# Reordering the first beats of a gated cross-attention kernel, and normalising the second stage's first two tiles inside the first stage

## The edit

At the start: VectorE applies the norm of batch 0 right after it has bounded the queries, ahead of the key bias and the query scales; of the constant tiles it fills VA ahead of the beats and KE (with three memsets and a cast) only at beat 8 of step -2; TensorE does the small query-bound product ahead of the first source projection; eleven loads of small vectors are issued by SyncE behind the weights and no longer by ScalarE, and ScalarE's tanh of the gates, which waits for them, moves from ahead of all beats to beat 7 of step -2.

At the seam: the tile part's XA takes the space of KE and its XN that of VA. SyncE loads x1's first two tiles into XA at the end of step 8. VectorE measures both in beat 0 of step 9, ahead of that beat's `layers` call; GpSimd takes the roots, VectorE the shifts, and ScalarE normalises tile 0 into XN in beat 3. The tile part then begins without the load and the statistics of tiles 0 and 1; ScalarE normalises tile 1 right after the copies of the first context transposes.

```diff
-        KE = sb("KE", [P, 2, PAIRS, 2, LAND], F16)
-        VA = sb("VA", [P, 3, HEADS, 32])
+        KE = XA[:].rearrange("p a n -> p (a n)").bitcast(F16).rearrange("p (a h e k) -> p a h e k", a=2, h=PAIRS, e=2)
+        VA = XNV[:].rearrange("p (a h d) -> p a h d", a=3, h=HEADS)
...
+            def first_tiles():                                     # SyncE, end of step BATCH
+                sp.wait_ge(xr_in, 16 * BATCH)
+                for e in range(2):
+                    sp.wait_ge(ps_full[e], BEATS * BATCH)
+                for i in range(2):
+                    sp.dma_start(XA[:, i, :], x1.rearrange("b d n -> (b d) n")[P * i:P * (i + 1), :]).then_inc(xr_in, 16)
...
+            with nc.allow_non_contiguous_dma(reason="small vectors of parameters, once"):
+                for dst, src in VECTORS:
+                    sp.dma_start(dst, src).then_inc(vectors_in, 16)      # SyncE; was ScalarE
...
             column_sums()                                          # TensorE
+            query_bound()
             for s in STEPS:
                 for k in range(BEATS):
                     if s == -2 and k == 2:
-                        query_bound()
-                    elif s == -2 and k == 3:
                         pe.wait_ge(eye_in, 16)
                         value_bias()
...
+                if s == BATCH + 1 and k == 3:                      # ScalarE
+                    act.wait_ge(aggr, (CH + 1) * (BATCH + 1) + 1)
+                    nc.scalar.activation(XNV[:, 0:N], XA[:, 0, :], ACT.Identity, bias=EARLY[:, 0, 3:4], scale=EARLY[:, 0, 2:3]).then_inc(rstd, 1)
...
-            act.wait_ge(vectors_in, 16 * len(VECTORS))
-            nc.scalar.activation(GATE[:], GRAW[:], ACT.Tanh).then_inc(gates, 1)
             for s in STEPS:
                 for k in range(BEATS):
                     beat(s, k)
+                    if s == -2 and k == 7:
+                        act.wait_ge(vectors_in, 16 * len(VECTORS))
+                        nc.scalar.activation(GATE[:], GRAW[:], ACT.Tanh).then_inc(gates, 1)
...
+            def first_stats():                                     # VectorE
+                dve.wait_ge(xr_in, 16 * (BATCH + 2))
+                dve.wait_ge(aggr, (CH + 1) * BATCH)
+                for i in range(2):
+                    for k in range(2):
+                        nc.vector.bn_stats(ST[:, i, k, :], XA[:, i, k * HALF:(k + 1) * HALF]).then_inc(stats, 1)
+                for i in range(2):
+                    dve.wait_ge(stats, 4 * BATCH + 2 * (i + 1))
+                    nc.vector.memset(PACE[:, i:i + 1], 0.0)
+                    nc.vector.bn_aggr(EARLY[:, i, 0:2], ST[:, i, :, :].rearrange("p k s -> p (k s)")).then_inc(aggr, 1)
+                dve.wait_ge(aggr, (CH + 1) * BATCH + CH)
+                nc.vector.tensor_scalar(EARLY[:, :, 2], EARLY[:, :, 1], LN_EPS, None, ALU.add).then_inc(aggr, 1)
...
             def beat(s, k):
                 maxima(*maxima_at(s, k))
+                if s == BATCH + 1 and k == 0:
+                    first_stats()
+                elif s == BATCH + 1 and k == 2:
+                    first_shift()
...
-                if k == 0:
+                if k == 0 and s > -2:
                     norm_apply(s + 2)
...
             norm_aggregate(0)
             bound_queries()
+            norm_apply(0)
             key_bias()
             scale_queries()
+            nc.vector.memset(VA.rearrange("p a h d -> p (a h d)"), 1.0).then_inc(consts, 1)
             for s in STEPS:
                 for k in range(BEATS):
-                    if s == -2 and k == 1:
+                    if s == -2 and k == 2:
                         value_bias()
-                        fill_tiles()
+                    elif s == -2 and k == 8:
+                        fill_keys()
                     beat(s, k)
...
-            load_x(0)                                              # tile part, SyncE
             load_c(0)
...
             exp_c(0)                                               # tile part, ScalarE
-            normed(0)
             high_x(0)
...
                     copy_e(s)
+                if s == 0:
+                    normed(1)
...
-            stats_x(0)                                             # tile part, VectorE
             max_c(0)
-            norm_shift(0, XN_OF)
             low_x(0)
...
-                if s + 1 < TILES:
+                if 1 <= s < TILES - 1:
                     stats_x(s + 1)
```

More of the change, by code:

```diff
@@ L55, in kept_tiles, with attention_phase @@
             "WD": sb("WD", [P, 2, IC, N], F16), "UNIT": sb("UNIT", [P, WEIGHTS]), "GATE": sb("GATE", [P, 4]),
+            "XA": sb("XA", [P, 2, N]), "XNV": sb("XNV", [P, 3 * HEADS * 32]), "EARLY": sb("EARLY", [P, 2, 4]),
             "EYE": sb("EYE", [P, P]), "EYEH": sb("EYEH", [P, P], F16)}
-def attention_phase(nc, IT, WG, WU, WD, UNIT, GATE, EYE, EYEH, x, ctx_t, g_xattn, g_ffn, wq_t, bq, wk_t, bk, proj, wm_p, bm, w1a_t, w1b_t, b1,
+def attention_phase(nc, IT, WG, WU, WD, UNIT, GATE, XA, XNV, EARLY, EYE, EYEH, x, ctx_t, g_xattn, g_ffn, wq_t, bq, wk_t, bk, proj, wm_p, bm, w1a_t, w1b_t, b1,
           bn_gamma, bn_beta, bn_mean, bn_var, w2_t, b2, eye, ident_t, wg_t, wu_t, wd_t, x1):
@@ L289, in keys_for_scores @@
                 sp.wait_ge(k_out, 32 * (b + 1))
-                if b >= 2:
+                if b == 0:
+                    sp.wait_ge(consts, 8)
+                elif b >= 2:
                     for e in range(2):
@@ L394, in _ @@
                 messages_out(s, 6)
+                if s == BATCH:
+                    first_tiles()
         @block.tensor
@@ L678, in _ @@
                     act.dma_start(dst[:], cols(src)).then_inc(qk_bias_in, 16)
-                for dst, src in VECTORS:
-                    act.dma_start(dst, src).then_inc(vectors_in, 16)
             def projected(b, use, i):
@@ L844, in value_bias, with fill_keys @@
                 nc.vector.tensor_copy(VBIAS[:], ps[0][:, 0:D]).then_inc(consts, 1)
-            def fill_tiles():
-                nc.vector.memset(VA[:].rearrange("p a h d -> p (a h d)"), 1.0).then_inc(consts, 1)
-                nc.vector.memset(KE[:].rearrange("p a h e k -> p (a h e k)"), 0.0).then_inc(consts, 1)
+            def fill_keys():
+                nc.vector.memset(KE.rearrange("p a h e k -> p (a h e k)"), 0.0).then_inc(consts, 1)
                 dve.wait_ge(consts, 6)
@@ L1185, in layers, with first_shift @@
                     low_hidden(s - 1, k - 9)
+            def first_stats():
[10 more added lines that the diff above has]
+                nc.vector.tensor_scalar(EARLY[:, :, 2], EARLY[:, :, 1], LN_EPS, None, ALU.add).then_inc(aggr, 1)
+            def first_shift():
+                dve.wait_ge(rstd, BATCH + 1)
+                nc.vector.scalar_tensor_tensor(EARLY[:, :, 3], EARLY[:, :, 0], -1.0, EARLY[:, :, 2], ALU.mult, ALU.mult).then_inc(aggr, 1)
             def beat(s, k):
                 maxima(*maxima_at(s, k))
+                if s == BATCH + 1 and k == 0:
+                    first_stats()
+                elif s == BATCH + 1 and k == 2:
+                    first_shift()
                 if k == BEATS - AHEAD - 1:
                     maxima_parts(s + 1)
-                if k == 0:
+                if k == 0 and s > -2:
                     norm_apply(s + 2)
@@ L1301, in high_xw, with first_roots @@
                     nc.gpsimd.tensor_copy(XW[:, 0, c, :], PASSED[b][:, c, :]).then_inc(xw_high, 1)
+            def first_roots():
+                pool.wait_ge(aggr, (CH + 1) * (BATCH + 1))
+                nc.gpsimd.tensor_tensor(EARLY[:, :, 2], EARLY[:, :, 2], MHALF[:, 0:2], ALU.pow).then_inc(rstd, 1)
             def add_bias(b):
@@ L1347, in beat @@
                     root(s + 3)
+                if s == BATCH + 1 and k == 0:
+                    first_roots()
                 measure = k - LOT_BEAT
@@ L1369, in _, with tile_phase @@
                         pool.wait_ge(bn2, 6)
-def tile_phase(nc, IT, WG, WU, WD, UNIT, GATE, EYE, EYEH, x1, ctx_t, ctx_in, sw_gate, sw_up, sw_down, inv_gate, inv_up, inv_inter, blocks, out):
+def tile_phase(nc, IT, WG, WU, WD, UNIT, GATE, XA, XNV, EARLY, EYE, EYEH, x1, ctx_t, ctx_in, sw_gate, sw_up, sw_down, inv_gate, inv_up, inv_inter, blocks, out):
     with ExitStack() as ctx:
@@ L1385, in tile_phase @@
         MHALF = sb("MHALF", [P, 1]); NMAGIC = sb("NMAGIC", [P, 1]); PMAGIC = sb("PMAGIC", [P, 1])
-        XA = sb("XA", [P, 2, N])
         XB = sb("XB", [P, 2, N])
         OUT = sb("OUT", [P, 2, N])
-        XN = sb("XN", [P, N]); XT = sb("XT", [P, 2, NT, P], F16)
+        XT = sb("XT", [P, 2, NT, P], F16)
         CX = sb("CX", [P, N]); ECX = sb("ECX", [P, N])
@@ L1404, in tile_phase @@
         SC = sb("SC", [P, 3, 3]); RSC = sb("RSC", [P, 3])
+        XN = XNV[:, 0:N]
         def pair(n):
@@ L1435, in tile_phase @@
         XN_OF, A_OF, Q_OF = 0, 1, 2
+        SKIPPED = (2, 0, 0)
         GATE_OF, UP_OF = 0, 1
@@ L1472, in load_x @@
             def load_x(t):
```

(29 more changed lines are left out.)

## What the kernel has to compute

```python
def reference(x, ctx, g_xattn, g_ffn, ...):          # x, ctx: (8, 256, 1024) float32
    x = x + tanh(g_xattn[0]) * xattn0(layernorm(x), ctx, ...)   # stage 1: attention part
    x = x + tanh(g_ffn[0])   * (layernorm(x) @ identity.T)      # stage 2: tile part, from here on
    x = x + tanh(g_xattn[1]) * linear_attention(layernorm(x), ctx, ctx)
    x = x + tanh(g_ffn[1])   * quantised_swiglu(layernorm(x), ...)
    return x

def xattn0(x, source, ...):                          # B=8, D=256, N=1024, 16 heads, landmarks K=128
    q = conv1(x, to_q_w, to_q_b);  k = v = conv1(source, to_k_w, to_k_b) @ proj_k
    prob = softmax(q_h^T k_h / 4)                    # per head, over 128 landmarks
    msg  = conv1(prob @ v_h, merge_w, merge_b)
    h    = relu(batchnorm(conv1(concat([x, msg]), mlp_w1, mlp_b1)))
    return conv1(h, mlp_w2, mlp_b2)
```

## Where the time went without the edit

| what | value |
|---|---|
| time, median of 3 runs (lowest to highest) | 1263.69 us (1262.6 to 1268.91) |
| profiled execution: its own time / its span | 1265.73 us / 1263.9 us |
| PE, DVE, ACT, POOL busy over the span | 84%, 71%, 45%, 26% |
| PE busy in 0 to 58 us | 19.43 us (11.19 + 8.24) |
| PE busy in 731 to 760 us, granted clock | 17.46 us, 0.72 |
| PE busy in 850 to 1180 us, granted clock | 320.04 us of 330, 1.00 |
| start of the tile part (its first load is issued) | 730.46 us |
| first context tile there: load issued; maximum on DVE; exponential on ACT | 730.83; 735.48 for 1.21; 736.78 for 1.15 |

### Its profile

The page is one execution under the profiler, slowest core; times in us unless marked ns, Lnnn a source line. Parts: engine busy times, 40 slices in busy tenths (PEclk is TensorE's granted clock), DMA queues, the critical chain, the costliest instruction groups (busy, mean ns, idle before and its releaser), DMA issues. The chain is left out here.

```text
span 1263.9 us, 16429 instructions
## 1 busy us (share of the span) xinstructions
PE 1066.6 (84%) x5888; PEld 551.2 (44%) x5888; DVE 896.2 (71%) x1708; ACT 562.8 (45%) x814; POOL 325.1 (26%) x281
## 2 busy tenths in 40 slices
PE   3366877999999998969694856999999999999955
PEld 3144433444545453423231334555555555555532
DVE  5586579798888987675634426787778788888862
ACT  0113334555555554637451313555554444454541
POOL 3001012233233232232322202223322222233321
PEclk9687788999999998989897978999999999999988
DMA  6443435758594836555433351111121212221000
GB/s 198 127 129 124 127 102 168 223 149 265 154 277 142 258 110 141 138 155 171 139 124 87 117 177 66 51 67 68 67 85 67 68 67 70 88 77 67 34 18 33
DMA packets 77424, 151.56 MB, mean 120 GB/s; under 512 B 28768, under 2 KB 33504, under 8 KB 76320
## 3 DMA queue, kind: packets, MB, share of 16 engines
q1 hardware_dynamic: 59376, 95.71, 24.5%
q10 hardware_dynamic: 12096, 33.58, 8.2%
q0 software_dynamic: 5872, 21.24, 5.4%
HBM read 106.45 MB, written 44.04 MB: 119 GB/s over the span
## 5 line engine op out<-in xcount | busy, mean ns | idle before, releaser
L1079 DVE TENSOR_REDUCE NMAX<-pm 128x4 f32<-128x512 f32 x256 | 164.0, 683 | 86.9 <-PE pm L399 86.4
L730 ACT ACTIVATE PT<-ps,SCALE 128x512 f32<-128x512 f32 x256 | 160.9, 680 | 110.6 <-PE ps L399 108.2
L1507 PE MATMUL t_pa<-IT,t_XT 128*128 128x512 f16 x768 | 174.0, 384 | 1.5 <-DVE t_XT L1851 1.5
L399 PE MATMUL pm<-WU,IT 128*128 128x256 f16 x512 | 88.0, 290 | 43.0 <-DVE NMAX L1079 21.9
L1760 POOL TENSOR_TENSOR t_RSTD<-t_VE,t_MHALF 128x1 f32<-128x1 f32 x48 | 33.3, 693 | 330.1 <-DVE t_VE L1805 330.1
L399 PE MATMUL pw<-INV,W1MP 128*128 128x512 f16 x256 | 91.2, 398 | 31.3 <-DVE MSG L1110 31.3
L1507 PEld LDWEIGHTS t_pa<-IT,t_XT 128*128 128x128 f16 x768 | 75.8, 99 | 87.6 <-issue 3.9
L399 PE MATMUL pw<-XW,W1P 128*128 128x512 f16 x384 | 98.6, 395 | 3.7 <-DVE XR L1127 2.3
L399 PE MATMUL ps<-IT,KE 128*128 128x512 f16 x256 | 79.5, 390 | 20.2 <-ACT PT L730 8.7
L1675 ACT ACTIVATE t_XBF<-t_XB,t_NMR,t_RSTD 128x1024 bf16<-128x1024 f32 x16 | 19.9, 1241 | 170.3 <-DVE t_NMR L1809 170.3
L1330 POOL CAST HH<-H 128x512 f16<-128x512 f32 x64 | 49.7, 777 | 163.1 <-ACT H L751 163.1
(11 more groups left out here) (280 smaller groups left out, 2055.4 us busy)
## 6 DMA issues: line engine op xcount, KB each, us to landing
head_messages<-MU SPq DMA_DIRECT2D x64, 256.0 KB, 3.4
WG<-in_ctx_t ACTq DMA_DIRECT2D x8, 1024.0 KB, 5.1
WD<-in_x ACTq DMA_DIRECT2D x8, 1024.0 KB, 6.1
q_parts<-WD SPq DMA_DIRECT2D x32, 256.0 KB, 2.8
IT<-q_parts SPq DMA_DIRECT2D x64, 128.0 KB, 3.0
XR<-in_x ACTq DMA_DIRECT2D x8, 1024.0 KB, 8.3
MSG<-head_messages SPq DMA_DIRECT2D x16, 512.0 KB
x<-XR ACTq DMA_DIRECT2D x16, 512.0 KB, 3.4
```

The source lines that it names most:

```text
L399: return nc.tensor.matmul(dst, l, r, start=first, stop=last, **kw)
L730: nc.scalar.activation(PT[:, g % 2, 2 * j + e, :], ps[e][:], ACT.Exp, scale=SCALE[:, b % 3:b % 3 + 1]).then_inc(ps_read[e], 1)
L1079: nc.vector.tensor_reduce(NMAX[:, t:t + 2, 2 * p:2 * p + 2], pm[i][:].rearrange("p (t e k) -> p t e k", t=2, k=LAND), AX_X, ALU.max, negat ...
L1507: return nc.tensor.matmul(dst, l, r, start=first, stop=last, **kw)
```

## Measured

New time over old: 0.9862, so faster.

The changed kernel takes 1248.75 us (median of 6 runs, 1246.51 to 1251.6), the kernel before 1265.24 us (median of 6, 1262.53 to 1268.91) beside it: ratio 0.9862, 95% interval 0.9842 to 0.9881. The profiled execution took 1247.67 us, its span is 1245.9 us.

A forecast was written before the change was run, and what follows sets the result against it. The prediction took both ends touched as latency chains with TensorE idle, and TensorE as nearly full from 760 us on. Its terms, 11 + 4 + 5 - 2.7, about 17 us less, gave 1247 us, 1241 to 1255 in 8 of 10 cases.

The forecast's parts named there:

- The start, 11 us: At the kernel's start: low half ends near 24 us; the chain through queries to the first maxima moves 11 us earlier.
- The seam, 4 and 5 us: At the tile part's beginning: `identity` starts 4 us earlier; tile 1's transpose, with linear attention behind it, about 5 us less.
- The statistics' place, 2.7 us lost: At the attention part's end: statistics on VectorE ahead of the hidden layer's last low half cost about 2.7 us more.
- What was given back: Where the pipeline next waits for a transfer, or by a lower granted clock: some gain may be lost, no size given.
- The rival in which the eleven small loads on SyncE's queue delay the key and query transfers: With TensorE's clock also falling over longer waits, both gains vanish and 2.7 us are added: 1266 us; chance of slower 0.02.

## Looking back

### Why the prediction was right, and which of its terms were off

**What caused the gain.** Two chains of waits became shorter, and each counts by itself. With the start reordered alone the kernel took 0.9905 of its time before (0.9874 to 0.9935), about 12 us less; with the seam changed alone 0.996 (0.9942 to 0.9979), about 5 us less. The product, 0.9865, is close to the 0.9862 of both together. The main cause is the start, and in it the deferred fill of the key tile. With that fill put back ahead of the low half of the first input, and all else kept, the ratio was 0.9926 and not 0.9862, and the first query product came 6.9 us later. The fill holds VectorE for 6.3 us in the kernel before, from its first memset to its cast, and nothing needed it yet:

```profile
26.86 1.76 DVE L848 MEMSET KE<- 128x2048 uint32 x1 [0.38 <-issue]
...
33.15 0.23 DVE L853 CAST EYEH<-EYE 128x128 f16<-128x128 f32 x1
```

**The start, 11 us.** The prediction said that the first query product would come 11 us earlier and that the first maxima would follow. The product came 12.0 us earlier and the maxima 12.7 us. The sum was right and its parts uneven. Of the 12.0 us, 0.4 is chance: the small load that VectorE's sum of the query weights waits for landed that much sooner (12.91 against 13.35 us). Of the 11.5 us between that sum and the product (22.35 less 10.82), the deferred fill gives 6.9, the early bound product 1.8 and the early norm 0.9, each by taking that step back alone. That leaves 1.9 us. An estimate accounts for 0.8 of them: only with bound and norm both early does a small operation of VectorE meet GpSimd's cast, which makes it 0.84 us longer (1.00 for 0.16). Taking back either step saves that, so both figures are low by it, where only one should be. The rest stays open. The move of the small loads and of ScalarE's tanh was taken back by itself in no run. It let ScalarE copy the projected source at 19.44 us and not at 21.75, where the copy stood behind the tanh, though TensorE had that source ready at 19.4 and 19.3 us. An early norm alone wins little, since VectorE has the scales and the VA fill to do either way; it only lets GpSimd's cast run meanwhile.

**The clock, left out of the sum.** TensorE's first six query products took 2.74 us before, after a wait of 11.29 us, and 1.47 us after, behind a wait of 1.83 us. The granted clock over them was 0.50 and 1.00, the two levels, 1.2 and 2.4 GHz. That is 1.3 us which the forecast did not hold, of which 0.8 us reached the first maxima (22.02 us from the first query product to them before, 21.25 after). The Trainium skill, in "TensorE: Matmul & The Clock Gate", Part 1, says that "the default state is throttled, and activity releases the throttle". The trace agrees: with the fill put back, a wait of 10.11 us brings 2.74 us again, at a granted clock of 0.50. The gain isn't sure: with the start alone the wait was 3.30 us and the products took 2.74 us too, while with the tiles' statistics put behind the low half it was 2.62 us and they took 1.47.

**The seam, 4 and 5 us.** Tile 0's identity product was to start 4 us earlier, and tile 1's transpose, with tile 0's linear attention behind it, 5 us more. Counted from the part's first load the identity product started 4.3 us earlier and that linear attention 9.0 us. The reading that the context's load, maximum and exponential now hold tile 0's cast was right: ScalarE's exponential starts at 727.13 us and the casts at 728.28. By the first output tile the gain was 10.1 us in the changed kernel, but 7.1 us with the seam alone; each figure is from one profiled execution. In the rows below the third of each block lies 33 to 48 us behind the part's start. The columns are the stretch and its length, the busy time of PE, PEld, DVE, ACT and POOL, the granted clock, DMA share and GB/s.

Both parts of the change:

```profile
730.36:746.36 16.00, 16.00 (x74) 8.21 (x75) 2.50 (x6) 2.21 (x3) 0.00 (x0) 0.82 0.31 112
746.36:755.36 9.00, 4.81 (x29) 4.30 (x28) 6.33 (x17) 3.35 (x5) 0.55 (x1) 0.81 0.19 58
755.36:770.36 15.00, 14.14 (x87) 8.41 (x84) 10.59 (x22) 5.65 (x8) 4.80 (x3) 1.00 0.21 75
770.36:786.36 16.00, 13.36 (x75) 7.92 (x76) 8.84 (x24) 8.27 (x12) 1.08 (x2) 0.89 0.08 29
```

The seam alone:

```profile
745.12:761.12 16.00, 15.90 (x74) 8.30 (x75) 2.68 (x7) 2.21 (x3) 0.00 (x0) 0.83 0.31 115
761.12:770.12 9.00, 4.82 (x27) 4.30 (x26) 6.12 (x17) 3.35 (x5) 0.55 (x1) 0.81 0.19 58
770.12:785.12 15.00, 15.00 (x77) 8.20 (x76) 9.95 (x21) 4.72 (x5) 4.80 (x3) 0.89 0.19 70
785.12:801.12 16.00, 12.50 (x70) 7.48 (x69) 8.58 (x23) 9.31 (x13) 1.08 (x2) 0.79 0.10 34
```

The first two rows agree. Then the clock is 1.00 and 0.89 in one, 0.89 and 0.79 in the other, with fewer matmuls done (87 against 77). The 2.9 us between the two come between 33 and 62 us behind the start, and they come with the clock: TensorE's one wait there of more than 0.3 us, for the quantised tile, is 3.26 us in both, while one half of tile 1's identity product took 5.34 us against 7.03 and a product with the gate weights 5.30 against 6.04.

**The statistics' place, 2.7 us lost.** This term was mis-sized. The four statistics and their aggregation, put on VectorE ahead of the last low half of the hidden layer, were to take 3.2 us and cost 2.7. TensorE's wait for that low half grew from 3.10 to 4.99 us, so 1.9 us were lost. VectorE had 0.5 us of idle time there before. The statistics took 2.84 us (705.02 to 707.86), and VectorE was free for them 0.4 us sooner behind TensorE's last product than it had been before. With the statistics put behind the low half the wait was 3.08 us and the kernel took 0.9821 (0.98 to 0.9843) of its time before, against 0.9862 (0.9842 to 0.9881).

**What was given back.** In the profile the changed kernel led by 12.7 us at the first maxima, by 14.2 us at the keys of batch 2 and by 12.0 us at those of batch 3. Between these two it took 74.76 us, the kernel before 72.53 us. No cost of the change shows in this: with the start alone that stretch took 72.18 us, and with the whole change but the tiles' statistics put behind the low half 72.53 us. In the slow stretch, 153 to 180 us of the changed kernel, the granted clock was 0.73 and 0.77; the stretch of before that answers to it, 167 to 192 us, has 0.86 and 0.87. What decides in which runs it stays low was not settled. The forecast had allowed for such a loss in its range.

**The total.** 11 + 4 + 5 - 2.7 made 17 us; measured were 16.5 us (1265.24 - 1248.75), and 18.0 us between the two spans. That it came so close is in part luck, since misses cancel. In the profile 12.7 us were won by the first maxima; 1.9 went to the statistics' place and another 2.7 were gone by the tile part's first load, where the lead was 8.1 us; the tile part then won 10.1 us up to its first output tile. The 2.7 us were not isolated: with the start alone the lead did not shrink but grew over the same way, from 9.9 to 12.7 us. The rival in which the eleven small loads on SyncE's queue delay the key and query transfers did not occur: SyncE issued the last of them at about 20 us and wrote the keys out at 27.27 us, as soon as they were there.

### What to carry to other kernels

Follow the first long wait of the bottleneck engine back along the helping engine's own order, and ask of every instruction there who needs it and when: constant fills are cheap in share (6.3 of 1264 us) and dear in place. Moving work into an idle tail is right, but put it behind the one instruction for which another engine is waiting. Test such steps one at a time, counted from a common event: here the fill was worth 6.9 us and the norm, the more obvious move, 0.9 us. Such figures do not add up where two steps meet, as bound and norm do here.

### What the runs showed of the hardware that was not expected

Two operations of VectorE with two inputs in SBUF took longer beside a GpSimd cast that reads SBUF. In the kernel after, an operation on one column took 1.00 us:

```profile
14.72 2.54 POOL L1336 CAST WG<-WD 128x1024 f16<-128x1024 f32 x2 [1.44 <-DVE WD L1006]
...
15.29 0.61 DVE L857 TENSOR_SCALAR KBIAS<-ps,BK 128x128 f32<-128x128 f32 x2
15.81 0.42 DVE L834 TENSOR_REDUCE QBOUND<-pm 128x1 f32<-128x256 f32 x1
...
16.26 1.00 DVE L836 SCALAR_TENSOR_TENSOR QUNIT<-QBOUND 128x1 f32<-128x1 f32 x1
```

It ended at 17.26 us, when the casts did (14.72 + 2.54). In the kernel before, with no cast beside it, it took 0.16 us. The two operations in front, which read PSUM, were not held. With the norm put back late the casts fell beside the low half instead, and its first instruction took 2.02 us for 1.16:

```profile
20.98 2.53 POOL L1335 CAST WG<-WD 128x1024 f16<-128x1024 f32 x2 [7.56 <-DVE WD L1006]
22.56 2.02 DVE L1011 TENSOR_TENSOR WG<-WD,WG 128x1024 f16<-128x1024 f32 x1 [0.93 <-POOL WG L1335]
```

The Trainium skill, in "SBUF — State Buffer", section "Who interferes with whom", says that a VectorE instruction with two SBUF inputs contends with a GpSimd instruction that reads SBUF. The trace agrees in both places: 0.84 us in the first, 0.86 us in the second.

The clock's level varies from run to run behind nearly the same waits. The first identity product took 7.36 us in one kernel and 8.24 us in another (granted clock 0.72 and 0.64), behind waits of 6.05 and 6.13 us, and the way from the tile part's first load to its first output tile took 82.0 us (with the statistics behind the low half), 83.8 us (the whole change) and 86.7 us (with the key fill put back early, and with the seam alone), in kernels whose tile part is the same.
